# Order of the weights v, q, k, o with four staging buffers, and the last 64 feed-forward columns stacked high and low on 128 rows

**Profile.** One profiled execution on the slowest core, in us unless ns is written; L12 is line 12 of the kernel. 1 busy time (PEld: TensorE's weight loads), 2 busy tenths in 40 slices (PEclk: granted clock), 3 DMA queues, 4 the chain that ended last, 5 costly groups with the idle time before them and its releaser, 6 DMA issues.

```text
span 1158.4 us, 16337 instructions
## 1 busy us (share of the span) xinstructions
PE 1085.9 (94%) x5754; PEld 751.6 (65%) x5754; DVE 729.5 (63%) x1200; ACT 555.8 (48%) x966; POOL 484.0 (42%) x291
## 2 busy tenths in 40 slices
PE   4699999999999999999999787978999999999995
PEld 3587746555554646555443565765899999998784
DVE  2327967878777778877872787422366666663163
ACT  3211365656566565656567223311356666663125
POOL 3211477784848588684877430172000000003500
PEclk7799999999999999999999988997999999999997
DMA  8835350412423150412392451070357777765603
GB/s 243 274 102 147 117 137 24 92 42 59 115 65 83 37 141 16 98 49 56 83 237 91 147 154 34 26 212 0 82 148 221 211 217 222 213 195 109 91 1 145
DMA packets 152197, 137.09 MB, mean 118 GB/s; under 512 B 43377, under 2 KB 119409, under 8 KB 151872
## 3 DMA queue, kind: packets, MB, share of 16 engines
q1 hardware_dynamic: 143552, 113.97, 35.7%
q0 software_dynamic: 8576, 22.23, 6.9%
HBM read 80.24 MB, written 31.47 MB: 96 GB/s over the span
## 4 chain that ended last, share of the span: by engine, by line
PE 85%; DVE 6%; issue 2%; DMA 2%; ACT 2%; SPq 1%; POOL 1%; ACTq 0%; DVEq 0%
PE bank L744 24%; PE bank L1017 12%; PE bank L886 11%; PE bank L899 10%; PE bank L836 10%; PE bank L824 8%; PE bank L911 4%; PE bank L799 4%; DVE xTlo L1409 1%; PE bank L751 1%; DVE mx L1475 1%; DMA wt_d<-w_stage0lo 1%; SPq L394 1%; ACT rows L1376 1%; DVE rows L1618 1%
## 5 line engine op out<-in xcount | busy, mean ns | idle before, releaser
L1475 DVE TENSOR_REDUCE mx<-bank 128x1 f32<-128x512 f32 x512 | 325.1, 681 | 98.3 <-PE bank L836 96.3
L1234 ACT ACTIVATE prob<-bank 128x512 f32<-128x512 f32 x512 | 289.6, 597 | 190.2 <-PE bank L886 176.9
L674 POOL TENSOR_TENSOR psum<-psum,prob 128x1024 f32<-128x1024 f32 x122 | 286.9, 2395 | 0.0
L886 PE MATMUL bank<-Qs,Ks 97*128 97x512 f32 x512 | 207.8, 422 | 1.0 <-ACT prob L1234 0.9
L836 PE MATMUL bank<-Ks,Qs 96*128 96x512 f32 x512 | 189.4, 406 | 1.4 <-DVE mx L1475 1.1
L886 PEld LDWEIGHTS bank<-Qs,Ks 97*128 97x128 f32 x512 | 95.3, 188 | 111.5 <-ACT prob L1234 74.2
L674 POOL TENSOR_TENSOR psum<-prob,prob 128x1024 f32<-128x1024 f32 x32 | 75.8, 2389 | 137.6 <-PE bank L911 133.4
L899 PE MATMUL bank<-prob,V 128*32 128x512 f32 x1024 | 131.4, 601 | 0.0
L836 PEld LDWEIGHTS bank<-Ks,Qs 96*128 96x128 f32 x512 | 96.4, 189 | 41.3 <-DVE mx L1475 12.0
L723 POOL DMA_DIRECT2D oe_d<-oe_sb x16 | 8.8, 548 | 256.5 <-ACT oe_sb L1356 255.5
L1301 ACT ACTIVATE sa<-bank 128x256 f32<-128x256 f32 (+1 forms) x72 | 32.7, 455 | 156.8 <-PE bank L744 119.8
(11 more groups left out here) (219 smaller groups left out, 2134.1 us busy)
## 6 DMA issues: line engine op xcount, KB each, us to landing
raw<-in_L_ffn_W_dram SPq DMA_DIRECT2D x120, 256.0 KB
Ks<-plane_khi SPq DMA_DIRECT2D x64, 128.0 KB, 2.3
Qs<-plane_qhi SPq DMA_DIRECT2D x64, 128.0 KB, 2.4
raw<-in_L_ffn_sw_dram SPq DMA_DIRECT2D x30, 256.0 KB
xin<-in_L_attn_x_dram SPq DMA_DIRECT2D x16, 256.0 KB, 7.5
Wsl<-wt_d SPq DMA_DIRECT2D x16, 256.0 KB, 4.0
v_d<-v_sb POOLq DMA_DIRECT2D x16, 256.0 KB, 2.3
Ks<-plane_klo SPq DMA_DIRECT2D x32, 128.0 KB, 2.3
```

The source lines that it names most:

```text
L674: po.tensor_tensor(psum[:, pr], (prob[0] if kc == 1 else psum)[:, pr], prob[kc % RING][:, pr], ALU.add).then_inc(sem("sum_done"), 1)
L886: nc.tensor.matmul(score_at(v, i), Ks[v.b][0:97, hh, kc * P:(kc + 1) * P], Qs[v.b][0:97, hh, v.hf * HALF:(v.hf + 1) * HALF], start=True, s ...
L1234: ACTV(prob[kc % RING][:, hh, :], score_at(v, i), ACT.Exp, scale=SCALE).then_inc(sem("exp_done"), 1)
L1475: ins = RED(mx[(hf + ahead) % 2][:, 4 * hh + qt, part:part + 1], src, AX.X, ALU.max)
```

**Timings so far.**

- median of three runs: 1157.25 us
- the profiled execution: 1160.04 us, span 1158.4 us
- TensorE busy: 1085.9 us (94%)
- VectorE busy: 729.5 us (63%)
- ScalarE busy: 555.8 us (48%)
- GpSimd busy: 484.0 us (42%)
- mean granted TensorE clock: 0.964
- DMA: 137.09 MB, mean 118 GB/s

**Task.**

```python
def lora_linear(x, W, b, Bm, Am):          # RANK 16, SCALING 0.5
    out = jnp.einsum('bld,od->blo', x, W) + b
    upd = jnp.einsum('blr,or->blo', jnp.einsum('bld,rd->blr', x, Bm), Am)
    return out + SCALING * upd
q = _split(lora_linear(x, Wq, bq, Bq, Aq))   # k and v alike; 16 heads of 32
scores = jnp.einsum('bhqd,bhkd->bhqk', q, k) * SCALE
out = jnp.einsum('bhqk,bhkd->bhqd', jax.nn.softmax(scores, axis=-1), v)
x = _layernorm(x + lora_linear(merge(out), Wo, bo, Bo, Ao))
# mixture of 8 experts, each takes its first 256 tokens, hidden size H = 704
probs = jax.nn.softmax(xt @ Wg, axis=-1)
eidx = jnp.argmax(probs, axis=-1)
...
h = jax.nn.silu(jnp.einsum('ecd,edh->ech', xd, W1)) * jnp.einsum('ecd,edh->ech', xd, W3)
oe = jnp.einsum('ech,ehd->ecd', h, W2).reshape(E * C, d)
out = jnp.take(oe, jnp.minimum(flat, E * C - 1), axis=0) * (gate * keep)[:, None]
shared = jax.nn.silu(xt @ sw1) * (xt @ sw3) @ sw2
x = _layernorm(x + out + shared)
```

**Change tried.** Prologue: the weights are treated in the order v, q, k, o. The A factors are turned with four transposes of 128 columns for all weights together, and each pair of factors is split on its own, when its weight needs it. There are four staging buffers of high and low part. The stores of weights move from GpSimd's queue to SyncE's. Value tiles 0 and 1 come before the k weight, 2 to 7 behind it, and 8 to 10 between the projections, so that `PRO_ORDER` holds 5 and no longer 8; the x tiles 8 to 15 are turned between the projections. The load of the o weight and the last x tiles comes behind the loads of the first slices of q and k. A one-element activation is issued at the start of ScalarE.

Feed-forward: the low part of the last chunk's hidden tile is written to rows 0 to 63 of the tile that has the high part on rows 64 to 127, and W2's last 64 rows are loaded on both halves. Its low part is zero on rows 0 to 63. The last chunk then takes two matmuls with 128 rows per tile in place of three with 64.

```diff
--- before.py
+++ after.py
@@ -49,7 +49,7 @@
 FC = 6
 FTAIL = F - 5 * P
 EPS = 1e-5
-W_ORDER = (0, 1, 2, 3)
+W_ORDER = (2, 0, 1, 3)
 RSTACK = 80
 SPLIT = ((0, 0), (0, 1), (1, 0))
 
@@ -122,9 +122,9 @@
     return sum(KC - k for k in SUMS[:n])
 LAST_SMAX = smax_uses(1)[-1]
 PRO_USES = smax_uses(1) + smax_uses(2, 0, 4) + [("mrow",)] + smax_uses(2, 4, EARLY[0])
-PRO_ORDER = ("vvvv a vm vm vm vm a vm vm vm vm a vm vm vm vm a wm pm pm pm pm s vm "
-             "vmq vm vm a wm vm s vm vm vm a pm pm pm pm wm vm sq vm vm vm a wm r "
-             "s vm vm vm vm a pm pm pm pm q")
+V_FIRST = 11
+PRO_ORDER = ("vvvv a vm vm vm vm a wm pm pmm pm pm s vm vmm q vm vm a wm vm s vmm vm "
+             "vm a pm pmm pm pm wm mm s q vm vm vmm vm a wm m s r pmm pmm pmm pmm q")
 PRO_PROJ = [(1, 0), (1, 1), (0, 0), (0, 1), (1, 0), (1, 1), (0, 0)]
 
 
@@ -296,8 +296,10 @@
     v_sb = [stp(f"v_sb{i}", [P, D], F32) for i in range(2)]
     bs = stp("bs", [P, 4, D], FR)
     as_ = stp("as_", [P, 4, D], FR)
+    spare = Arena(nc, small_at - V_BYTES * 2 - 2 * DC * DC * P * 2 - 4 * L * 4, small_at)
+    w_stage += [[spare(f"w_stage{i}{s}", [P, D], FR) for s in ("hi", "lo")] for i in (2, 3)]
     raw = Arena(nc, region, small_at)
-    lora_a = raw("lora_a", [P, 4, DC, RANK], F32)
+    lora_a = raw("lora_a", [P, DC, 4, 2 * RANK], F32)
     lora_b = raw("lora_b", [P, 4, D], F32)
 
 
@@ -359,7 +361,8 @@
 
     def staged(n, dc):
 
-        return (n if n < 2 else n - 1) * DC + dc
+        k = (n - 1) * DC + dc
+        return (k % 4, k // 4) if n < 3 else (k % 2, 2 + (k - 2 * DC) // 2)
 
     def x1_bank(t):
 
@@ -386,12 +389,12 @@
 
 
         for m in range(4):
-            sp.dma_start(lora_a[:, m], Am[m].rearrange("(c p) r -> p c r", p=P)).then_inc(sem("lora_ld"), 16)
+            sp.dma_start(lora_a[:, :, m, 0:RANK], Am[m].rearrange("(c p) r -> p c r", p=P)).then_inc(sem("lora_ld"), 16)
 
         def load_b(m):
 
             for r in range(0, RSTACK, RANK):
-                sp.dma_start(lora_b[r:r + RANK, m], Bm[m]).then_inc(sem("b_ld_first" if m == 0 else "b_ld"), 16)
+                sp.dma_start(lora_b[r:r + RANK, m], Bm[m]).then_inc(sem("b_ld_first" if m == W_ORDER[0] else "b_ld"), 16)
 
         def load_w(n):
             if n >= 2:
@@ -404,18 +407,25 @@
                     sp.wait_ge(sem("x_t"), t - 7)
                 sp.dma_start(xin[t % 8][:], x_rows[t * P:(t + 1) * P, :]).then_inc(sem(f"x_ld{t % 8}"), 16)
 
+        def store_w(n):
+            for dc in range(DC):
+                i, _ = staged(n, dc)
+                sp.wait_ge(sem("w_lo"), n * DC + dc + 1)
+                for s in range(2):
+                    sp.dma_start(wt_d[W_ORDER[n], s][:, dc, :], f32(w_stage[i][s][:])).then_inc(sem(f"w_st{i}"), 16)
+
         load_w(0)
-        load_b(0)
+        load_b(W_ORDER[0])
         load_x(0)
-        for m in range(1, 4):
+        load_w(1)
+        for m in W_ORDER[1:]:
             load_b(m)
-        load_w(1)
         load_x(1)
         load_w(2)
         sp.dma_start(bv_bc[:], bias[2].rearrange("(o d) -> o d", o=1).to_broadcast([P, D])).then_inc(sem("bv_ld"), 16)
-        load_w(3)
         load_x(2)
-        load_x(3)
+        store_w(1)
+        store_w(2)
 
 
         def load_slot(c):
@@ -460,15 +470,17 @@
             stack(b, 1, 1)
             stack(b, 0, 1)
 
-        for i in range(2):
-            for s in range(2):
-                sp.wait_ge(sem(f"w_st{i}_{s}"), 16 * 4)
+        for i in range(4):
+            sp.wait_ge(sem(f"w_st{i}"), 32 * 2)
         load_slot(0)
+        load_x(3)
+        load_w(3)
         stack_unit(0, 2, 4)
         for i in range(2):
             sp.wait_ge(sem(f"v_st{i}"), 16 * NT // 4)
         sp.wait_ge(sem("x_t"), NT)
         load_v(0, 0)
+        store_w(3)
         put_mrow(0, 0, PRO_USES.index(("mrow",)) + 1)
 
         def half(v):
...
@@ -547,7 +558,11 @@
             sp.dma_start(db, up_cols(wb, c)).then_inc(sem(f"raw13_ld{c % 2}"), 16)
 
         def load2(wc, c):
-            sp.dma_start(raw2[c % 2][tail(c):P, :], wc[c * P:min((c + 1) * P, F), :]).then_inc(sem(f"raw2_ld{c % 2}"), 16)
+            if c < FC - 1:
+                sp.dma_start(raw2[c % 2][:], wc[c * P:(c + 1) * P, :]).then_inc(sem(f"raw2_ld{c % 2}"), 16)
+            else:
+                for p0 in (0, P - FTAIL):
+                    sp.dma_start(raw2[c % 2][p0:p0 + FTAIL, :], wc[c * P:F, :]).then_inc(sem(f"raw2_ld{c % 2}"), 16)
 
         def load_set(wa, wb, wc, done, chunks):
 
@@ -628,36 +643,25 @@
                          pattern=[[-1, P]], channel_multiplier=1).then_inc(sem("const"), 1)
 
 
-        def store_w(n, dc):
-            k = staged(n, dc)
-            po.wait_ge(sem("w_lo"), n * DC + dc + 1)
-            for s in range(2):
-                po.dma_start(wt_d[W_ORDER[n], s][:, dc, :], f32(w_stage[k % 2][s][:])).then_inc(sem(f"w_st{k % 2}_{s}"), 16)
-
         def store_v(t):
             po.wait_ge(sem("v_done"), t + 1)
             po.dma_start(v_d[t * P:(t + 1) * P, :], v_sb[t % 2][:]).then_inc(sem(f"v_st{t % 2}"), 16)
 
         po.wait_ge(sem("const"), 2)
+        po.memset(lora_a[:, :, :, RANK:2 * RANK], 0.0).then_inc(sem("as_zero"), 1)
+        po.wait_ge(sem("as_zero"), 1)
         po.memset(f32(as_[0:RSTACK]), 0.0).then_inc(sem("as_zero"), 1)
-        po.wait_ge(sem("as_zero"), 1)
+        po.wait_ge(sem("as_zero"), 2)
         po.memset(f32(Ks[0][96:97, :, :]), 1.0).then_inc(sem("ks_ones"), 1)
-        for n in range(2):
-            for dc in range(DC):
-                store_w(n, dc)
-        for t in range(2 * DC):
+        for t in range(V_FIRST):
             store_v(t)
-        t, dc = 2 * DC, 0
+        t = V_FIRST
         for w in "".join(PRO_ORDER.split()):
             if w == "a":
                 store_v(t)
                 t += 1
-            elif w == "s":
-                store_w(3, dc)
-                dc += 1
         for i in range(2):
-            for s in range(2):
-                po.wait_ge(sem(f"w_st{i}_{s}"), 16 * 6)
+            po.wait_ge(sem(f"w_st{i}"), 32 * 4)
         po.memset(f32(Ks[1][96:97, :, :]), 1.0).then_inc(sem("ks_ones"), 1)
         po.wait_ge(sem("ks_ones"), 2)
 
@@ -703,6 +707,9 @@
             residual(i)
 
 
+        po.wait_ge(sem("y_done"), NT)
+        po.memset(f32(w2[1][0:FTAIL, FC - 1]), 0.0).then_inc(sem("w2_zero"), 1)
+        po.wait_ge(sem("w2_zero"), 1)
         po.wait_ge(sem("xd_zero"), 16)
         po.wait_ge(sem("routed"), 1)
         for t in range(NT):
@@ -757,16 +764,16 @@
 
         pe.wait_ge(sem("const"), 2)
         pe.wait_ge(sem("lora_ld"), 16 * 4)
-        for n, m in enumerate(W_ORDER):
-            for oc in range(DC):
-                mm = nc.tensor.transpose(bank[n][0:RANK, oc * P:(oc + 1) * P], lora_a[:, m, oc, :], ident[:])
-            mm.then_inc(sem("a_t"), 1)
+        pe.wait_ge(sem("as_zero"), 1)
+        for oc in range(DC):
+            mm = nc.tensor.transpose(bank[7][:, oc * P:(oc + 1) * P], lora_a[:, oc].rearrange("p m r -> p (m r)"), ident[:])
+        mm.then_inc(sem("a_t"), 1)
 
         def weights(n, start=0, stop=DC):
 
             m = W_ORDER[n]
             pe.wait_ge(sem("a_lo"), n + 1)
-            pe.wait_ge(sem("b_lo"), 1 if n == 0 else 2)
+            pe.wait_ge(sem("b_lo"), n + 1)
             pe.wait_ge(sem(f"w_ld{n % 2}"), 16 * (n // 2 + 1))
             for dc in range(start, stop):
                 k = n * DC + dc
@@ -780,8 +787,8 @@
                                       start=False, stop=True)
                 mm.then_inc(sem("w_mm"), 1)
 
-        def turn_x(i):
-            for t in range(4 * i, 4 * i + 4):
+        def turn_x(start, stop):
+            for t in range(start, stop):
                 pe.wait_ge(sem(f"x_ld{t % 8}"), t // 8 * 16 + 16)
                 if t >= 4:
                     pe.wait_ge(sem("x_lo"), t - 3)
@@ -790,7 +797,7 @@
         def make_v(t, quarters=range(DC)):
 
             if 0 in quarters:
-                pe.wait_ge(sem("w_lo"), 3 * DC)
+                pe.wait_ge(sem("w_lo"), DC)
                 pe.wait_ge(sem("x_lo"), t + 1)
                 if t >= 2:
                     pe.wait_ge(sem("v_done"), t - 1)
@@ -801,13 +808,15 @@
             if DC - 1 in quarters:
                 mm.then_inc(sem("v_mm"), 1)
 
+        weights(0)
+        turn_x(0, 4)
+        weights(1)
         pe.wait_ge(sem("a_lo"), 4)
-        weights(0)
-        turn_x(0)
-        weights(1)
-        turn_x(1)
+        for t in range(2):
+            make_v(t)
+        turn_x(4, 8)
         weights(2)
-        for t in range(4):
+        for t in range(2, 8):
             make_v(t)
 
 
@@ -841,10 +850,12 @@
             mm.then_inc(sem("wk_full"), 1)
 
         for n, (m, ph) in enumerate(PRO_PROJ[:4]):
+            if n == 0:
+                pe.wait_ge(sem("w_lo"), 3 * DC)
             project_unit(m, ph, 0, range(DC), n or None, 48)
-            make_v(4 + n)
-        turn_x(2)
-        turn_x(3)
+            turn_x(8 + 2 * n, 10 + 2 * n)
+            if n:
```

(134 more changed lines are left out.)

**Estimate beforehand.** TensorE was taken to wait for other engines until about 49 us and then be busy nearly throughout. Prologue 3 + 6 - 1.5, about 7.5 us, plus feed-forward 7.4 us, about 15 us less: 1142 us, range 1135 to 1149 us.

**After the run.** New time over old: 0.9817, so faster.

The changed kernel takes 1138.5 us (median of nine runs, 1135.79 to 1142.24); the kernel before takes 1160.8 us (median of ten, 1154.59 to 1163.32). The ratio is 0.9817, with a 95% interval of 0.9798 to 0.9837: 19 to 23 us less. The prediction was 1142 us, with 1135 to 1149 us as its range, so the time lies inside.

The account below looks back on a forecast made before the run.

Parts of the forecast that it names:

- The buffers and the new order take away some 6 us of waits: Prologue, up to 49 us: four buffers, v first and two value tiles between the weights remove some 6 us of TensorE's waits.
- Factors split one by one start TensorE 3 us earlier: Start of the prologue: TensorE begins the first weight at about 12.2 us instead of 15.55, some 3 us earlier.
- 1 to 2 us return as waits for VectorE, where the maxima have fewer quarters beside them: Stretch of running maxima: three value tiles, 12 quarters, leave it, so 1 to 2 us return as TensorE's waits for VectorE.
- 32 matmuls of 0.23 us, 7.4 us, and the same distance for 64 rows: Feed-forward, last columns: dropping the third product saves 32 matmuls on 64 rows, 0.23 us each, 7.4 us on a busy TensorE.
- The second load of 128 KB should be hidden: Feed-forward: the second load of 128 KB, ten times, costs no time because DMA is at a 0.65 share there.

**Why the prediction was right, and where its terms were not.**

The forecast was 15 us less, 1142 us; the kernel takes 1138.5 us, 21 us less by the ratio of 0.9817. Direction and range held. The sum was 7.5 us for the prologue and 7.4 us for the feed-forward stage. The gain was 6 us larger than that, and a little luck hides it: from the ten-run median of 1160.8 us the same 15 us would have given 1146 us. One term had the wrong sign at the mark where it can be read.

By the times the main cause of the gain is that TensorE waits less in the prologue and does its work there at a higher clock: it reaches the attention loop at 124.5 us in place of 134.4. The prologue's changes alone took 1146.5 us against 1160.1 us (ratio 0.9883, 0.9855 to 0.9912), 13.6 us less. The feed-forward changes alone took 1152.3 us (ratio 0.9937, 0.9915 to 0.9958), 7.3 us less. The traces divide the gain otherwise: 9.0 us lie ahead of the first matmul with W2 and 11.7 us between the first and the last. Both halves are real; which is the larger rests on the times, and the difference between the two accounts stays open. The rest of this part goes through the steps.

*The buffers and the new order take away some 6 us of waits.* Right in mechanism, sized from the waits alone. Of TensorE's listed waits up to 49 us, those that end with a staged half fell from 10.1 to 2.7 us, and ScalarE's listed waits for stores from 13.0 us to none. With two staging buffers in place of four in the changed kernel, ScalarE waited 7.75 us for one store and the attention loop began at 130.5 us instead of 124.5. Those 6 us are what the buffers are worth there, and they pass through the step that failed, told next: they arise at the first value tile, whose wait for the last A factor grew from 4.53 to 9.72 us. By the first matmul with W2 1.1 us of them was left. The new prologue as a whole brought the start of the attention loop from 134.4 to 137.7 us (four traces of the old one) to 124.5 to 125.2 us (three of the new one). What the prediction left out is the clock: from 11.4 to 49 us TensorE's granted clock was 0.64 before and 0.91 after. In the changed kernel, matmuls of 512 columns start 0.43 us apart from 29.8 to 34.5 us, where the granted clock is 0.50 (1.2 GHz), and 0.23 us apart right behind, where it is 1.00 (2.4 GHz). So a wait that goes can also make the work behind it faster. The Trainium skill, in "TensorE: Matmul & The Clock Gate" ("What's actually happening"), says that the gate sets the clock by how busy the engine has been. The traces agree: 20.71 us busy at 0.64 and 28.88 us busy at 0.91. How much of the gain beside the buffers is the order v, q, k, the value tiles between, the stores' move to SyncE's queue or the early activation was not separated.

*Factors split one by one start TensorE 3 us earlier.* This is the step that failed. The start came even 4.1 us earlier, at 11.43 us, but it is not on the path. The A factors of k and o are now split behind the first two weights, TensorE waits 4.53 us for the last of them before the first value tile, and it comes out of that wait at half clock. With all A factors split first, the first weight started at 14.9 us and the attention loop began at 119.9 us, 4.6 us earlier than in the changed kernel: 2.4 us at the first value tile, and 2.3 us from its first twelve matmuls, which ran at full clock in that run. So at that mark the term was no gain of 3 us but a loss of 4.6 us, hidden by the other terms. This is one trace against one, and in the whole kernel nothing was left of it: that run took 1140.2 us. The value tiles need none of these factors; they wait because all factors were turned into one bank, number 7, that the second value tile overwrites.

*1 to 2 us return as waits for VectorE, where the maxima have fewer quarters beside them.* Right in size: from the first matmul of the maxima to the first of the attention loop TensorE's idle time went from 0.3 to 1.85 us. The cause is shown in part only: of the listed waits there 0.7 us end with a maximum and 0.9 us, at the very end, with the transfer of the row of maxima.

*32 matmuls of 0.23 us, 7.4 us, and the same distance for 64 rows.* Right as far as it goes, and by the traces too small. Dropping the third product alone, still on 64 rows, shortened a visit to the last chunk from 2.28 to 1.81 us. That is 0.47 us for two matmuls, as counted. "K=32 single mm = same time as K=128", says the Trainium skill in "TensorE: Matmul & The Clock Gate" ("Why this matters for your kernels"), and the trace agrees for 64 rows: 0.235 us apart, beside 0.233 us for 128. What the term lacks is the change between the two heights. Three products on 128 rows, as many matmuls as before, took 1.87 us a visit: 0.41 us less, for two starts that come 0.1 us late going in and two coming out. Over 13 visits that is another 5 us. By the traces of the kernel before and the changed one, eight visits of an expert save 0.88 us each, 7.0 us, three visits with four tiles 1.33, 1.32 and 1.37 us, 4.0 us, and the last, in two parts and partly at half clock, about 1.5 us; 12.5 us together. The Trainium skill's "TensorEngine Tiling (Array Packing)" ("Key Properties") says that changing the tiling mode, other than changing the tile, drains the engine. The page gives no time for it and does not say whether a plain matmul on 64 rows is such a change. The late starts would agree with it, but no run here shows that they are a drain.

*The second load of 128 KB should be hidden.* Wrong. An expert should take 25.13 - 0.88 = 24.25 us, and takes 24.53 us on average. Without that load the experts came every 24.25 us and ScalarE's wait of 8.4 us in six experts for the next weights was gone. DMA was at a share of about 0.75 either way: a share says nothing on whether one load comes in time. It cost 0.28 us an expert, some 2 us in the experts' stage; between the first and the last matmul with W2 the run without it was 1.5 us shorter, and its whole time, one run of 1138.7 us, does not differ. The feed-forward stage gave 398.4 - 386.7 = 11.7 us between its first and its last matmul with W2: 12.5 us counted, less 2 us for the load, and some 1 us that went in the stretch named next.

What stays open: the stretch of the indirect scatters, up to some 785 us. ScalarE stands still there, for 13 to 29 us at a time, and the profile puts the wait to "remote" and names no instruction. From 735 to 800 us TensorE is idle for 12 to 14 us in eight of the nine traces, whether the first matmul with W2 comes at 741 or at 754 us, and for 18.7 us in the run that had all A factors first, where it comes at 737 us. So the changed kernel kept its 9 us across the stretch, and that run lost its 4.6 us there. Why was not found, and one trace does not say whether an arrival as early as that always waits longer.

**What to carry to other kernels.**

A TensorE that is busy 100% can still lose time between matmuls: list the distances of the starts, not the busy share, and look where the number of rows changes. An earlier first instruction is worth only what reaches a mark behind the next wait; before splitting a preparation into pieces, ask who waits for the last piece. And price a larger load by what it does to the load behind it, not by the share of DMA in use: here 0.28 us a period at a share of 0.75.

**What the runs showed of the hardware.**

A visit of TensorE from 128 rows to 64 rows and back costs about 0.4 us at full clock, with no wait in the profile: starts 0.22, 0.34, 0.32 and 0.22 us apart where 0.12, 0.24, 0.24 and 0.12 us stand without the change of rows. Here rows that hold zeros were cheaper than fewer rows between neighbours of 128: the same six matmuls took 1.87 us with their surroundings in place of 2.28.

A wait of 4.53 us was followed by matmuls 0.43 us apart for some 5 us, at a granted clock of 0.50; without the wait the same matmuls ran 0.23 us apart, at 1.00.

A second load of 128 KB for each expert made ScalarE wait 8.4 us in six experts for the weights of the next one, and each period was 0.28 us longer, though the DMA share was 0.75 with the load and 0.74 without.
